# Eight consecutive tokens in each partition: another token layout for the x and output transfers

## The edit

Before, partition p of tile n of a sample held token 128 n + p. After it, it holds token 8 p + n, so that the n tiles of a partition are consecutive rows of the tensor in memory. A load of four tiles then reads runs of 4 KB at a distance of 8 KB, a store of two tiles writes runs of 2 KB, and a store of one tile runs of 1 KB, both also 8 KB apart. The output uses the same layout. The sizes of all transfers, their order and all work on the engines are unchanged.

```diff
-    x_v = x.rearrange("b (n p) h -> p (b n) h", p=P)
-    out_v = out.rearrange("b (n p) h -> p (b n) h", p=P)
+    x_rows = x.rearrange("b (p n) h -> b p n h", p=P)
+    out_rows = out.rearrange("b (p n) h -> b p n h", p=P)
+
+    def tiles_of(rows, d, n):
+
+        return rows[d // TPS, :, d % TPS:d % TPS + n, :]
...
-            sp.dma_start(xr[:, 0:TB, :], x_v[:, 0:TB, :]).then_inc(x_in[0], 16)
+            sp.dma_start(xr[:, 0:TB, :], tiles_of(x_rows, 0, TB)).then_inc(x_in[0], 16)
...
-            sp.dma_start(xr[:, TB:2 * TB, :], x_v[:, TB:2 * TB, :]).then_inc(x_in[1], 16)
+            sp.dma_start(xr[:, TB:2 * TB, :], tiles_of(x_rows, TB, TB)).then_inc(x_in[1], 16)
...
-                sp.dma_start(xr[:, i * TB:(i + 1) * TB, :],
-                             x_v[:, i * TB:(i + 1) * TB, :]).then_inc(x_in[i], 16)
+                sp.dma_start(xr[:, i * TB:(i + 1) * TB, :], tiles_of(x_rows, i * TB, TB)).then_inc(x_in[i], 16)
...
-                    sp.dma_start(out_v[:, d:d + n, :], xr[:, d:d + n, :]).then_inc(out_done, 16)
+                    sp.dma_start(tiles_of(out_rows, d, n), xr[:, d:d + n, :]).then_inc(out_done, 16)
...
-            act.dma_start(out_v[:, d:d + 2, :], xr[:, d:d + 2, :]).then_inc(out_done, 16)
+            act.dma_start(tiles_of(out_rows, d, 2), xr[:, d:d + 2, :]).then_inc(out_done, 16)
```

## The computation

```python
# x (2, 1024, 256); expert_idx (2,); Wi (8, 256, 1024); Wo (8, 1024, 256)
h = gelu(einsum('bsh,bhi->bsi', x, Wi[expert_idx]) + bi)      # exact gelu
r = einsum('bsi,bih->bsh', h, Wo[expert_idx]) + bo + x
y = (r - mean(r)) * rsqrt(var(r) + 1e-12) * gamma + beta
U_o, V_o = gram_schmidt(U), gram_schmidt(V)                   # (256, 32) each
basis = U_o @ V_o.T
pooled = y.mean(axis=1)                                       # over the tokens
act = sigmoid(relu(pooled @ gate_w1.T + gate_b1) @ gate_w2.T + gate_b2)
strength = act * sigmoid(safety_score)
feats = (y @ basis) @ basis.T[:, :32]
out = y + strength * (feats @ resp_w.T + resp_b + safety_bias)
```

## Baseline

| what | us |
|---|---|
| median of 3 runs | 131.57 (130.93 to 132.93) |
| profiled execution, own time | 130.59 |
| its span | 129.0 |
| TensorE busy | 120.4 (93%) |
| VectorE busy | 97.4 (76%) |
| ScalarE busy | 73.2 (57%) |
| GpSimd busy | 68.0 (53%) |

### Its profile

The page is one execution under the profiler, slowest core; times in us unless marked ns, Lnnn a source line. Parts: engine busy times, 40 slices in busy tenths (PEclk is TensorE's granted clock), DMA queues, the critical chain, the costliest instruction groups (busy, mean ns, idle before and its releaser), DMA issues.

```text
span 129.0 us, 2450 instructions
## 1 busy us (share of the span) xinstructions
PE 120.4 (93%) x769; PEld 105.0 (81%) x769; DVE 97.4 (76%) x322; ACT 73.2 (57%) x164; POOL 68.0 (53%) x130
## 2 busy tenths in 40 slices
PE   5989996799999999999999999999999999999950
PEld 5858886599988899999888999998889769696730
DVE  3297999966999989678898766776597548878780
ACT  4159996544249978962999636219994040123340
POOL 6266465167886765788875567776641020221230
PEclk9999999999999999999999999999999999999997
DMA  1789769981000000000000000000000000043036
GB/s 48 219 239 327 238 127 323 327 280 51 8 3 0 0 0 0 5 0 3 0 0 0 5 0 0 0 0 5 0 3 0 0 0 0 5 163 131 31 105 220
DMA packets 9725, 9.24 MB, mean 72 GB/s; under 512 B 1690, under 2 KB 9458, under 8 KB 9714
## 3 DMA queue, kind: packets, MB, share of 16 engines
q1 hardware_dynamic: 9170, 8.80, 22.0%
q10 hardware_dynamic: 544, 0.30, 0.8%
HBM read 7.00 MB, written 2.10 MB: 71 GB/s over the span
## 4 chain that ended last, share of the span: by engine, by line
PE 77%; DVE 8%; SPq 3%; DMA 3%; issue 3%; POOL 2%; ACT 1%; POOLq 0%
PE dn L942 35%; PE up L905 16%; PE tp L905 6%; PE up L1010 5%; PE misc L905 3%; DMA wi_raw<-in_L_cond_Wi 3%; PE tp L863 3%; DVE h_lo L604 2%; DVE xr L675 2%; PE dn L927 2%; PE tp L848 1%; PE misc L1037 1%; DVE wo_lo L553 1%; SPq L265 1%; POOL gs_n L336 1%
## 5 line engine op out<-in xcount | busy, mean ns | idle before, releaser
L336 POOL TENSOR_TENSOR gs_n<-gs_row,half_pos 64x1 f32<-64x1 f32 x32 | 24.4, 763 | 25.9 <-DVE gs_row L567 25.4
L942 PE MATMUL dn<-wo_hi,h_hi 128*128 128x256 f32 x128 | 32.7, 285 | 1.0 <-DVE wo_hi L716 1.0
L942 PE MATMUL dn<-wo_lo,h_hi 128*128 128x256 f32 x128 | 33.4, 292 | 0.1
L942 PE MATMUL dn<-wo_hi,h_lo 128*128 128x256 f32 x128 | 32.5, 288 | 0.7 <-DVE h_lo L604 0.7
L942 PEld LDWEIGHTS dn<-wo_hi,h_hi 128*128 128x128 f32 x128 | 22.7, 190 | 1.6 <-ACT h_hi L408 1.2
L942 PEld LDWEIGHTS dn<-wo_lo,h_hi 128*128 128x128 f32 x128 | 22.7, 190 | 1.4 <-issue 1.3
L942 PEld LDWEIGHTS dn<-wo_hi,h_lo 128*128 128x128 f32 x128 | 22.4, 190 | 1.5 <-DVE h_lo L604 0.9
L340 POOL TENSOR_TENSOR gs_f<-gs_ne,neg_two 64x1 f32<-64x1 f32 x31 | 18.5, 598 | 2.6
L345 POOL TENSOR_TENSOR rstd<-ve,half_neg 128x1 f32<-128x1 f32 x16 | 9.3, 583 | 18.2 <-DVE ve L631 17.0
L604 DVE TENSOR_TENSOR h_lo<-up,h_hi 128x512 fp32r<-128x512 f32 x20 | 13.7, 683 | 3.0 <-ACT up L410 2.8
L905 PE MATMUL up<-xT_hi,wi_hi 128*128 128x512 f32 x40 | 15.7, 392 | 0.2 <-ACT wi_hi L444 0.2
(11 more groups left out here) (166 smaller groups left out, 241.7 us busy)
## 6 DMA issues: line engine op xcount, KB each, us to landing
xr<-in_x SPq DMA_DIRECT2D x4, 512.0 KB, 7.6
wo_raw<-in_L_cond_Wo SPq DMA_DIRECT2D x2, 1024.0 KB, 6.0
out<-xr SPq DMA_DIRECT2D x6, 256.0 KB, 2.2
wi_raw<-in_L_cond_Wi SPq DMA_DIRECT2D x4, 256.0 KB, 3.5
wi_raw<-in_L_cond_Wi SPq DMA_DIRECT2D x1, 1024.0 KB, 6.3
gb<-in_L_cond_gamma SPq DMA_DIRECT2D x2, 128.0 KB, 4.6
gb<-in_L_cond_beta SPq DMA_DIRECT2D x2, 128.0 KB, 5.6
out<-xr ACTq DMA_DIRECT2D x1, 256.0 KB, 2.6
```

The lines of the kernel that those rows point to most:

```text
L336: finish(g.tensor_tensor(gs_n[:, i:i + 1], d, half_pos[0:2 * R, :], ALU.pow))
L942: last = nc.tensor.matmul(dn[d % 2][:, 0:H], h[:, k, cut], w[:, b, k, :], start=False, stop=(n == len(order) - 1))
```

## Expected

TensorE was taken to bound the kernel, busy 120.4 of 129.0 us. From 131.57 us, 0.3 us at the start and 0.1 us at the end were subtracted, giving 131.2 us, likely 130.1 to 132.4.

## On the chip

Run time went up by 0.85%.

The kernel became slightly slower: 131.97 us median of 20 runs (131.53 to 133.74) against 131.29 us (130.35 to 133.13) for the kernel before. The ratio is 1.0085, 95% interval 1.0056 to 1.0113, so 0.7 to 1.5 us. That ratio leaves out, as slow, every run more than 1.5% above the fastest of its own kernel, which takes five of the 20 runs before (132.82 us and up) but only two of the 20 after (133.60 and 133.74 us), as the limit of the changed kernel lies higher; over all 20 runs of each the means are 131.47 and 132.35 us, 0.9 us apart (0.4 to 1.4 by resampling the runs). The profiled execution took 131.72 us with a span of 129.9 us; before they were 130.59 and 129.0 us.

A forecast was written before the change was run, and what follows sets the result against it.

The forecast's parts named there:

- The end: Last two single-tile stores, 2.6 us from issue to landing uncovered by compute: if two-tile stores ahead drain faster, about 0.1 us saved.
- The strongest way to a slower time: Last stores: 1 KB runs at 8 KB stride write at half rate, doubling 1.9 us, about 133.4 us; slower by over 2%: 0.04.
- The start: First x load, 512 KB: about 1.4 us instead of 1.7, so x and the weights behind it come 0.3 us earlier.
- Passing it on: After 10 us the chain goes on over ScalarE and VectorE; nearly all of the 0.3 us should be passed on.
- the only places where a transfer ends a wait: Compute instructions stay unchanged; the change acts only at start and end, later x blocks landing long before needed and giving nothing.

## Looking back

### Why the prediction was wrong

The forecast was 131.2 us, 0.4 us under the 131.57 us it started from: 0.3 us from the x load at the start and 0.1 us from the stores at the end. Measured was a ratio of 1.0085 (1.0056 to 1.0113) at 131.97 us. The time lies in the forecast range, and the change is within 2% as given the most chance, but it went the other way.

**The main cause is the landing of the last stores.** The change puts the runs of every store 8 KB apart, and such a store is confirmed later: 2.6 us instead of 2.2 from issue to landing for two tiles, 3.1 instead of 2.6 for one. Nothing covers the last landing, so the span ends 3.7 us after the last VectorE operation instead of 3.2. With the stores alone in the new layout the end grew by the same 0.5 us and the kernel lost 0.83% (0.39 to 1.27%), as much as with the whole change; with an order of the same runs that landed at 3.9 us the end grew by 1.4 us and the kernel lost 1.4% (0.8 to 1.9%). With only the last five stores in the new layout the end again grew by 0.5 us and the loss was 0.38% (-0.01 to 0.77%); with only the first four neither grew (ratio 0.9982, 0.9930 to 1.0033).

**The end: the step that failed.** The prediction said that the stores might drain faster and save 0.1 us. It had a size for the packets, none for what follows them. The two-tile packets did get longer and fewer, at the same 340 GB/s, but the landing of the last store moved from 0.3 to 0.4 us after the start of its last packet to 0.8 to 0.9 us. The term should have been +0.5 us. The strongest way to a slower time, 1 KB runs at a stride of 8 KB written at half the rate, was the right place with the wrong mechanism and size: most of the stores' time kept its rate, and the cost was 0.5 us, not 1.9.

**The start: a rate that packet length does not set.** The prediction saved 0.3 us by moving the first x load from 308 to 376 GB/s. The 308 is an average of the first 4 us, in which the load only begins; between 3 and 4 us its 1 KB runs already moved at 386 GB/s, so longer runs had nothing to gain. The 376 came from a stretch with 4 KB runs without gaps beside 1 KB runs and was given to 4 KB runs with gaps, and there the rate fell: 250 GB/s in the changed kernel, 282 with the loads alone changed, against 384 with 4 KB runs that follow each other. The first x load took 3.8 and 3.9 us to land in the two kernels with gaps, 3.6 to 3.8 in the eight with the loads of before, and 3.4 without gaps. That the last is 0.3 us less, as hoped, is luck: its rate is that of the 1 KB runs.

**Passing it on.** The prediction also said that nearly all of an earlier x landing would reach the end. With the gapless loads x landed 0.3 us earlier, and no gain is measured (ratio 1.0012, 0.9973 to 1.0051), though 0.3 us is too little for that interval to exclude. The chain waits for weight cuts behind x, and their landings scatter by more than 0.3 us from run to run. In the eight kernels whose loads are those of before, the first GELU started between 9.89 and 11.23 us, and the six of them at a mean clock of 0.988 or more ended their last VectorE operation between 125.8 and 126.8 us. The 10.90 and 126.2 us of the changed kernel lie inside both, so the 0.4 us by which its start was late in the profile are not shown to be an effect of the change.

**What was right.** The compute engines kept their work, and on the chain that ended last the start and the end were the only places where a transfer ends a wait. Beside the chain ScalarE waited 3.2 us instead of 1.5 for the weights of the second sample, while the x loads behind them moved at 228 GB/s; the distance between the two chains stayed 0.4 us, so this reached nothing.

**What stays open.** The trace places 0.5 us. The ratio gives 0.7 to 1.5 us, all runs together 0.4 to 1.4, and the stores alone 0.3 to 1.3 over all runs; 0.5 us lies inside the last two, so a second cost is not shown. The loads can hold a part (alone: ratio 1.0019, 0.9976 to 1.0063). Why 8 KB is slow is open. Run length is out (2 KB runs without gaps landed in 2.0 to 2.1 us), gaps as such are out (4 KB apart: 2.0 to 2.1), and so is a cost that grows with distance (16 KB apart: 2.0 to 2.2). The same addresses written in another order, with a pattern of one dimension more, took 3.1 us, so the order in which the parts of a store reach the memory may play a role. Which parts meet where was not measured. The kernels with 4 KB and 16 KB also ran on another chip than the experiments with 8 KB, which ran on two; on those two, stores in the old layout took 2.2 to 2.3 us and those 8 KB apart 2.5 to 2.7 alike.

### What to carry to other kernels

Longer runs and fewer packets are no gain by themselves: here runs of 1 KB already moved at 386 GB/s. Read a transfer's rate where the engines are busy with it alone, and not from a stretch in which it begins. Then ask where the runs lie in memory, and try the neighbouring distances before giving a layout up. For the last store of a kernel, read the time from issue to landing and not only the packets' rate, since the end of the kernel waits for the confirmation; for a store in the middle, the same slower landing showed no cost here. A difference of 0.4 us at the start of one profiled execution should be held against several kernels with the same loads before it is explained.

### What the runs showed of the hardware

A store of 256 KB from 128 partitions issued by SyncE landed in 2.0 to 2.3 us with runs that follow each other (1 KB or 2 KB), or with 2 KB runs 4 KB or 16 KB apart; with 2 KB runs 8 KB apart it took 2.5 to 2.7 us, in each of the four kernels that had it. A load of 512 KB moved at 377 to 386 GB/s between 3 and 4 us with runs that follow each other, of 1 KB (eight kernels) or 4 KB (one), and at 250 and 282 GB/s with 4 KB runs 8 KB apart (two kernels); distances of 4 and 16 KB were not tried for loads. The Trainium skill, page "DMA: Bandwidth & Descriptors", section "Latency and other measured facts", gives transfer rates for rows of the partitions at large powers of two, from 512 KiB up, which fall as the distance grows to 4 MiB, and offers colliding memory channels as an unverified inference. No run here has such distances; these runs show an effect of one power of two far below them, on the rate of loads and mainly on the landing of stores, and for stores with no loss at its half or its double.

The issue of a store got cheaper with fewer runs (332 ns instead of 372 for two tiles) and dearer with one more dimension in the address pattern (538 ns).
